# Two places for the side work of a convolution, and a third convolution on float32r halves

### Which function is being tuned?

```python
def gcn_conv(x, W, src, dst, n):            # layer 0, called twice
    h = x @ W
    norm = dinv[src] * dinv[dst]
    return segment_sum(h[src] * norm[:, None], dst, num_segments=n)
...
# layer 3: the same kind of convolution to 128 columns, then a small decoder
h = relu(gcn_conv(x, edge_index, W_conv, b_conv))
z = h @ W_lin + b_lin
d = relu(z @ W_dec1 + b_dec1)
out = d @ W_dec2 + b_dec2
...
x = _layernorm(x + L3(x))
```

### Which lines change?

In c1 and c2 the transposes of the previous block move from piece 1 to piece 3, and the product with the weights moves to piece 0 of the block after; VectorE's last step on a block moves with it. c3 gets halves of its 128-column table, made by VectorE ahead of the products, one float32r product for each half, a heavy-row path of its own with fetches by GpSimd, seven slots in place of nine, and an extra zero column behind each strip so that a product covers 126 columns per block. The identity products that add the node's own row now follow piece 0.

```diff
+TURN, MULTIPLY = 3, 0
...
-        if q == 1:
+        if q == TURN:
...
-        if q == 3:
+        if q == MULTIPLY:
...
-                        if d > 0:
+                        if d > 0 and q == TURN:
                             tail.pe(pe, q, d - 1, 1 - h, (d - 1) // 2)
+                        if d > 1 and q == MULTIPLY:
+                            tail.pe(pe, q, d - 2, h, (d - 2) // 2)
...
-                    if not isinstance(d, int) or d > 0:
-                        tail.dve(dve, d - 1, 1 - h, n - 1 + h)
+                    if not isinstance(d, int) or d > 1:
+                        tail.dve(dve, d - 2, h, n - 1)
...
-SET, SLOTS = 4, 9
+SET, SLOTS = 4, 7
...
+                pe.wait_ge(picked, 1)
+                for b in range(NB):
+                    ins = t_.matmul(pd[0:HEAVY, 0:H0], chosen[:, b, :], H[:, b, 0:H0], start=(b == 0), stop=(b == NB - 1))
+                ins.then_inc(gathered, 1)
...
-                    for m, d in enumerate(group):
-                        t_.matmul(po[0:H0, i % 2, m * P:m * P + P], H[:, d, 0:H0], k["ident"][0:P, 0:P], start=(m == 0), stop=False,
-                                  skip_group_check=True)
...
+                        if i == 0:
+                            pe.wait_ge(split, q + 1)
+                        if q == PIECES - 1:
+                            pe.wait_ge(compact, 1)
+                            pe.wait_ge(fetched[i % 2], 16 * sum(len(sets[n]) for n in range(i % 2, i + 1, 2)))
+                            t_.matmul(sums(i)[:, :, 0:P], heavy_rows[:, :], heavy[:, i % 2, 0:len(group), :],
+                                      start=False, stop=False, skip_group_check=True)
...
-                            ins = t_.matmul(po[0:H0, i % 2, 0:w], H[:, b, 0:H0], piece(n, group)[0:P, :, t * P:t * P + P],
-                                            start=False, stop=(b == NB - 1), skip_group_check=True)
+                            for half in range(2):
+                                ins = t_.matmul(sums(i), halves[:, b, H0 * half:H0 * half + H0],
+                                                piece(n, group)[0:P, :, t * P:t * P + P + 1].bitcast(fp32r),
+                                                start=(b == 0 and half == 0), stop=(b == NB - 1 and half == 1), skip_group_check=True)
...
+                        if q == 0:
+                            for m, d in enumerate(group):
+                                t_.matmul(sums(i)[:, m, 0:P], H[:, d, 0:H0], k["ident"][0:P, 0:P], start=False, stop=False,
+                                          skip_group_check=True)
...
+                act.wait_ge(gathered, 1)
+                nc.scalar.copy(heavy_rows[:, :], pd[0:HEAVY, 0:H0]).then_inc(compact, 1)
                 act.wait_ge(flipped, 1)
                 nc.scalar.copy(turned_row, pz[0:NB, 0:P]).then_inc(rowed, 1)
...
+                for q in range(PIECES):
+                    part = slice(PB * q, PB * q + PB)
+                    keep = k["keep"][:, part].unsqueeze(2).to_broadcast([P, PB, H0])
+                    chain(v.tensor_scalar(top[:, q % 2, :, :].bitcast(i32), H[:, part, 0:H0].bitcast(i32), TOP, None, ALU.bitwise_and))
+                    chain(v.tensor_tensor(halves[:, part, 0:H0], top[:, q % 2, :, :], keep, ALU.mult))
+                    chain(v.tensor_tensor(top[:, q % 2, :, :], H[:, part, 0:H0], keep, ALU.mult))
+                    v.tensor_tensor(halves[:, part, H0:2 * H0], top[:, q % 2, :, :], halves[:, part, 0:H0], ALU.subtract).then_inc(split, 1)
...
+                def gather(i):
+                    for m, d in enumerate(sets[i]):
+                        nc.gpsimd.indirect_dma_start(heavy[:, i % 2, m, :], None, count_rows,
+                                                     bass.IndirectOffsetOnAxis(k["heavy_at"][:, d:d + 1], 0)).then_inc(fetched[i % 2], 16)
+
+                gather(0)
+                gather(1)
...
                     pool.wait_ge(normed, i + 1)
...
+                    if i + 2 < len(sets):
+                        gather(i + 2)
```

More of the change, by code:

```diff
@@ L1592, in _ @@
                         ins.then_inc(used, 1)
-                        if d > 0:
+                        if d > 0 and q == TURN:
                             tail.pe(pe, q, d - 1, 1 - h, (d - 1) // 2)
-                for q in range(PIECES):
-                    tail.pe(pe, q, NB - 1, (NB - 1) % 2, NB // 2)
+                        if d > 1 and q == MULTIPLY:
+                            tail.pe(pe, q, d - 2, h, (d - 2) // 2)
+                tail.pe(pe, MULTIPLY, NB - 2, (NB - 2) % 2, (NB - 2) // 2)
+                tail.pe(pe, TURN, NB - 1, (NB - 1) % 2, NB // 2)
+                tail.pe(pe, MULTIPLY, NB - 1, (NB - 1) % 2, NB // 2)
             @block.scalar
@@ L1649, in _ @@
                 tail.dve_begin(dve)
-                blocks_of(dve, step)
-                tail.dve(dve, NB - 1, (NB - 1) % 2, NB // 2)
+                step(0, 0, 0)
+                step(1, 1, 0)
+                step(2, 0, 1)
+                with dve.Fori(1, (NB - 1) // 2) as i:
+                    step(2 * i + 1, 1, i)
+                    step(2 * i + 2, 0, i + 1)
+                for d in (NB - 2, NB - 1):
+                    tail.dve(dve, d, d % 2, d // 2)
             @block.gpsimd
@@ L1674, in phase_decode @@
         WIDE = PB * P
-        T = s.sb("T", [L, SLOTS, SET * WIDE])
+        T = s.sb("T", [L, SLOTS, SET, WIDE + 1])
+        halves, heavy_rows, heavy = s.sb("halves", [P, NB, 2 * H0], fp32r), s.sb("heavy_rows", [HEAVY, H0]), s.sb("heavy", [HEAVY, 2, SET, P])
+        chosen = scratch[:, 12:16, :].rearrange("p b n -> p (b n)")[:, 0:NB * HEAVY].rearrange("p (b j) -> p b j", j=HEAVY)
+        top = scratch[:, 16:16 + PB, :].rearrange("p b (h n) -> p h b n", n=H0)
         dinv_row = s.sb("dinv_row", [H0, NB * P])
@@ L1692, in phase_decode, with sums @@
         stored = [s.sem(f"stored{h}") for h in range(2)]
+        cleared, picked, gathered, compact, split = (s.sem(n) for n in ("cleared", "picked", "gathered", "compact", "split"))
+        fetched = k["fetched"]["c3"]
+        count_rows = k["counts"].rearrange("d p (b q) -> (d p b) q", q=P)
         def piece(n, ds_):
-            return T[:, n % SLOTS, 0:len(ds_) * WIDE].rearrange("p (d n) -> p d n", n=WIDE)
+            return T[:, n % SLOTS, 0:len(ds_), :]
+        def sums(i):
+            return po[0:H0, i % 2, 0:len(sets[i]) * (P + 1)].rearrange("p (d n) -> p d n", n=P + 1)
         with nc.Block() as block:
@@ L1704, in load @@
                         sp.wait_ge(used, n - SLOTS + 1)
-                    sp.dma_start(piece(n, group), k["counts"][group[0]:group[-1] + 1, :, q * WIDE:(q + 1) * WIDE]
+                    sp.dma_start(piece(n, group)[:, :, 0:WIDE], k["counts"][group[0]:group[-1] + 1, :, q * WIDE:(q + 1) * WIDE]
                                  .rearrange("d p n -> p d n")).then_inc(landed[n % SLOTS], 16)
@@ L1737, in _ @@
                 t_.transpose(pz[0:NB, 0:P], k["dinv"][:, :], k["ident"][0:P, 0:P]).then_inc(flipped, 1)
+                pe.wait_ge(picked, 1)
+                for b in range(NB):
+                    ins = t_.matmul(pd[0:HEAVY, 0:H0], chosen[:, b, :], H[:, b, 0:H0], start=(b == 0), stop=(b == NB - 1))
+                ins.then_inc(gathered, 1)
                 pe.wait_ge(rowed, 1)
                 pe.wait_ge(ready, 16 * 7)
+                pe.wait_ge(compact, 1)
+                pe.wait_ge(cleared, 1)
                 for i, group in enumerate(sets):
@@ L1802, in scale @@
                         dve.wait_ge(relued, i)
-                    v.tensor_tensor(xs[:, 0:w], po[0:H0, i % 2, 0:w], dinv_row[:, group[0] * P:group[0] * P + w], ALU.mult
+                    by_block = (lambda t: t.rearrange("p (d n) -> p d n", n=P))
+                    v.tensor_tensor(by_block(xs[:, 0:w]), sums(i)[:, :, 0:P], by_block(dinv_row[:, group[0] * P:group[0] * P + w]), ALU.mult
                                     ).then_inc(scaled, 1)
@@ L1828, in final @@
                     dve.wait_ge(normed, i + 1)
+                v.tensor_tensor(chosen, k["iota"][0:P, 0:HEAVY].unsqueeze(1).to_broadcast([P, NB, HEAVY]),
+                                k["rank"][:, :].unsqueeze(2).to_broadcast([P, NB, HEAVY]), ALU.is_equal).then_inc(picked, 1)
+                for q in range(PIECES):
[5 more added lines that the diff above has]
+                    v.tensor_tensor(halves[:, part, H0:2 * H0], top[:, q % 2, :, :], halves[:, part, 0:H0], ALU.subtract).then_inc(split, 1)
+                dve.wait_ge(split, PIECES)
+                dve.wait_ge(gathered, 1)
                 dve.wait_ge(ready, 16 * 7)
@@ L1839, in _ @@
             def _(pool):
+                nc.gpsimd.memset(T[:, :, :, WIDE:WIDE + 1], 0.0).then_inc(cleared, 1)
+                def gather(i):
[4 more added lines that the diff above has]
+                gather(1)
                 for i, group in enumerate(sets):
@@ L2444, in build_program @@
             "group_start": s.sb("group_start", [1, 32], i32),
```

(4 more changed lines are left out.)

### Where does the old version spend its time?

How to read it: one execution, slowest core, us unless ns; L and a number is a source line. 1 busy time by engine, 2 the same in 40 slices (tenths; PEclk the granted TensorE clock), 3 DMA queues, 4 the chain that set the end, 5 groups by cost and what they waited for, 6 DMA issues and landing times. The chain is left out here.

```text
span 4396.5 us, 86903 instructions
## 1 busy us (share of the span) xinstructions
PE 3378.8 (77%) x18418; PEld 2431.1 (55%) x18419; DVE 2740.1 (62%) x9353; ACT 1721.8 (39%) x5554; POOL 1120.2 (25%) x882
## 2 busy tenths in 40 slices
PE   5555557888888885998843335899997799998988
PEld 4333335777777774766532224777886344544444
DVE  7999999999998884233378886777665200001523
ACT  1555552334444552011178875777673000000110
POOL 1788888888886000100000000000000000000000
PEclk9999999999999997999955557999999899999999
DMA  2444433566768773756565553433331443542074
GB/s 103 110 114 111 113 98 88 151 176 199 213 208 257 273 282 103 212 170 174 150 195 183 180 163 118 149 120 125 96 106 36 151 152 108 198 134 56 0 279 132
DMA packets 437185, 657.95 MB, mean 150 GB/s; under 512 B 98332, under 2 KB 293367, under 8 KB 436962
## 3 DMA queue, kind: packets, MB, share of 16 engines
q1 hardware_dynamic: 354306, 526.63, 38.3%
q10 hardware_dynamic: 53040, 121.95, 7.6%
q0 software_dynamic: 29744, 8.16, 2.7%
HBM read 439.64 MB, written 216.02 MB: 149 GB/s over the span
## 5 line engine op out<-in xcount | busy, mean ns | idle before, releaser
L1007 POOL DMA_INDIRECT slots<-all_B,put_index x800 | 1052.1, 1315 | 342.9 <-issue 240.2
L1842 POOL DMA_DIRECT2D out_dram<-all_B x7 | 8.6, 1227 | 2178.9 <-DVE all_B L1826 2178.9
L770 DVE TENSOR_SCALAR put_hot<-all_iota_bf,put_words_in 128x125 bf16<-128x125 bf16 x2400 | 445.3, 313 | 3.3 <-DMA put_words_in<-slots 3.3
L2377 DVE TENSOR_TENSOR upd_pre<-upd_po,upd_bias 125x512 f32<-125x512 f32 x25 | 17.3, 691 | 622.2 <-PE upd_po L2308 622.2
L1253 ACT ACTIVATE lm_raised<-lm_hot,srt_words 128x125 f32<-128x125 bf16 x1200 | 360.4, 385 | 87.1 <-DVE lm_top L1168 64.0
L1288 PE MATMUL lm_ps<-lm_v,lm_node 125*128 x1220 | 170.1, 184 | 275.2 <-DVEq L1155 100.6
L981 PE MATMUL put_ps<-put_right_in,put_left_in 128*128 128x125 f32 x2380 | 340.2, 292 | 47.5 <-ACT put_left_in L840 45.7
L1952 PE MATMUL att_ps<-att_right,att_left 128*125 128x125 f32 x2380 | 319.3, 286 | 66.9 <-ACT att_right L1973 53.5
L981 PEld LDWEIGHTS put_ps<-put_right_in,put_left_in 128*128 128x128 f32 x2380 | 300.0, 200 | 72.2 <-ACT put_left_in L840 52.7
L1952 PEld LDWEIGHTS att_ps<-att_right,att_left 128*125 128x125 f32 x2380 | 286.5, 190 | 95.6 <-issue 81.7
L840 ACT CAST put_left_in<-put_hot 128x640 f32 (+1 forms) x238 | 173.7, 730 | 414.2 <-DVE put_hot L770 391.0
(11 more groups left out here) (381 smaller groups left out, 5774.0 us busy)
## 6 DMA issues: line engine op xcount, KB each, us to landing
c_T<-counts SPq DMA_DIRECT2D x255, 312.5 KB, 3.3
pair<-put_T ACTq DMA_DIRECT2D x125, 625.0 KB
hot<-put_hot SPq DMA_DIRECT2D x480, 160.0 KB
att_ring<-hot SPq DMA_DIRECT2D x240, 320.0 KB, 3.2
gio_T<-pair SPq DMA_DIRECT2D x60, 1250.0 KB, 5.9
all_A<-in_edge_attr_dram SPq DMA_DIRECT2D x100, 448.0 KB
lm_planes<-src_rows SPq DMA_DIRECT2D x123, 320.0 KB, 3.8
counts<-put_T ACTq DMA_DIRECT2D x125, 312.5 KB
```

What stands on the lines that cost most here:

```text
L770: ins = v.tensor_scalar(hot[:, h, t, c * S:c * S + P], k["iota_bf"][:, :], words_in[:, j, c, t:t + 1], None, ALU.is_equal)
L1007: nc.gpsimd.indirect_dma_start(slots, bass.IndirectOffsetOnAxis(index[:, C * g + j:C * g + j + 1], 0), stage[:, C * g + j, :], None).then_ ...
```

### How fast was the old version?

| What | Value |
|---|---|
| median of 3 runs | 4401.98 us (4400.11 to 4403.63) |
| the profiled execution | 4398.5 us, span 4396.5 us |
| PE busy | 3378.8 us, 77% |
| DVE busy | 2740.1 us, 62% |
| ACT busy | 1721.8 us, 39% |
| c1's count products | 1748.2 to about 1940 us |
| c2's count products | about 1963 to 2192.8 us |
| c3, from the first piece's issue to the last product with counts | 4198.1 to 4379.1 us |

### What did the forecast say?

TensorE was taken to bound all three convolutions. Covering its wait for VectorE's row takes 33 us off and the third convolution 40 us off, giving 4329 us, with 4310 to 4352 as the range.

### Did it help?

Faster: a run takes 2.0% less time than it did.

The kernel after takes 4309.83 us (median of 8 runs, 4304.88 to 4312.26) against 4399.77 us before (8 runs, 4395.55 to 4403.63): 0.9795 of the time, 95% interval 0.9784 to 0.9806, or 89.9 us off. The forecast was 4329 us, 4310 to 4352; the time lies 0.2 us under that range. The profiled execution took 4302.85 us, span 4300.8; PE was busy 3333.9 us (78%), DVE 2750.1 us (64%), ACT 1717.4 us (40%).

A forecast was written before the change was run, and what follows sets the result against it.

The forecast's parts named there:

- TensorE's wait for VectorE's new row: First two convolutions, mostly the second: transposes two pieces later cover the 38.1 us wait except at phase ends; 33 us off.
- the third convolution: Third convolution: float32r products need about 50 us less of TensorE, 10 us goes back; 40 us off.
- 50 us less of TensorE's products: Third convolution: 300 float32r products replace plain ones holding TensorE 132.4 us; with heavy products added, about 50 us less.
- 10 given back for transfers and for later scales at the start: Third convolution: a set needs near 20 us of transfers against 17 of TensorE; this and later scales cost 10 us.
- the long ones: Third convolution: 300 float32r products at 0.25 us each take 76 us on TensorE.
- the heavy ones: Third convolution: seven heavy products add an estimated 6 us on TensorE.
- the 50 short products of the last set: Third convolution, last set: its products stay short and take about even time.
- 344 GB/s as full: Third convolution: 210 GB/s at a DMA share of 0.61 means 344 GB/s fills the engines; a set takes near 20 us.
- The way to slower: Third convolution: strips fed no faster than 194 GB/s, 206 us for 40 MB, kernel 4410 us; chance of slower 0.02.

### Why was the prediction too cautious?

The forecast said 73 us off: 33 for TensorE's wait for VectorE's new row in the second convolution, 40 for the third convolution, and nothing for any stage outside the convolutions. Measured were 89.9 us, from three causes. The later transposes took away that wait (39 us). Float32r products made the third convolution 40 us shorter. And VectorE's loops, written out a little longer, made an unrelated loop later in the program about 9 us faster. So two steps failed: the wait was sized 6 us too small, and the stage put at nothing gave about 9. The forecast also started from 4401.98 us, the median of three runs of the kernel before, where eight gave 4399.77.

- **The wait, mechanism right, size too small.** I counted 33 us from a recorded wait of 38.1 us, less what the ends of the two phases keep. The ends keep 3.6 us. But 24 steps of the second convolution went from 223.0 to 184.1 us, 38.9 us off; the first gained 1.0. A step of the second was shortened by 1.62 us, while the idle time shown ahead of its transposes was near 1.37 us. So a pause costs more than its recorded idle time. Where there is no pause, the transposes start while the record of the products ahead of them still has 0.16 us to run; in a pause this tail is counted as busy. The step that failed is the size of this term, by 6 us. The profile of the kernel before held the better number: the first convolution, with the same products and no such wait within its steps, took 185.0 us for 24 steps, 38.0 less than the second. With the transposes only one piece later than before the kernel took 4308.67 us, so it is the wait and not the exact place that counts.
- **The third convolution, total right, terms not.** Its stage went from 198.4 to 158.3 us, 40.1 off as forecast. The sum was 50 us less of TensorE's products, and 10 given back for transfers and for later scales at the start. The count and heavy products take 96.3 us in place of 139.0, so 43 us less and not 50: the long ones take 78.3 us and not 76, the heavy ones 7.3 and not 6, and the 50 short products of the last set, which I called even, take 10.7 us where 6.6 stood. So some 3 us were given back and not 10; the two errors cancel, and that the total fits is luck. Transfers do bind, as said, but TensorE stands close beside them: the middle runs at 382 GB/s with a full share while TensorE is busy 76 of 77 us, and with half of its products left out the stage was only 3.1 us shorter (4305.78 us for the kernel). But I took 344 GB/s as full, which made a set near 20 us; it came to 18 or 19. Put in alone, this part took 46.0 us off, and its stage 153.7 us. The Trainium skill's page "DMA: Bandwidth & Descriptors", section Bandwidth, gives 341 GB/s for a 1 MB and 425 for a 16 MB transfer, issued by GpSimd. The trace stands between, at 382 to 399 with pieces of 1250 KB issued by SyncE; a piece landed 17.1 us (median) behind its issue, so several were in flight.
- **The clock, missing from the forecast.** In the whole change the granted clock falls to 0.50, 1.2 GHz, from about 4270 us on, behind a pause of TensorE of 1.5 us, and stays there to the end; ten short products took 2.09 to 2.58 us. In the third convolution's change alone the pause there was 1.3 us, the clock stayed at 1.00 until the last count product, and ten took 1.33 to 1.42 us, the 50 together 6.6. So without the fall the short products would have been even, as forecast. From first to last count record it is 125.5 us against 119.3. This agrees with the two halves of the change, 48.7 and 46.0 us alone, adding up to 5 us more than the whole, a difference within the noise of the times. What makes the clock fall in one and not in the other was not tried.
- **A stage that I did not count.** The forecast had no term outside the three convolutions. The look-up loop of the segment maximum takes 439.3 us before and 430.5 after. It is 430.7 with the convolutions' new schedule alone, 439.4 with the third convolution alone and 439.3 with the small tables moved alone, which rules out the place of those tables. With nothing but VectorE's loops of the first two convolutions written out longer, in the old order, it is 428.1 us and the kernel 4387.48 us in place of 4399.22, although the stage is entered at the same moment. So about 9 us of the change come from the form of VectorE's program ahead of that loop. The step that failed is that the forecast put this stage, whose code is unchanged, at nothing.
- **The way to slower did not come near.** I had named a third convolution fed no faster than 194 GB/s. Its middle ran at 382.

What the chip does in that loop is not settled. The gap ahead of one maximum, 0.14 us in a pass before and about 0.01 after, has no releaser in the trace. The Trainium skill's page "Runtime: NRT & Kernel Launch", section "Instruction fetch mechanics", says that an engine's program is streamed in blocks, and that a taken branch to a place outside what is held has to wait for a fetch. A loop's pace would then hang on where it lies in the program; that fits, but no row here shows such a fetch, and whether it is the place or something else about the longer program was not separated.

### What carries over to other kernels?

Put the consumer of a slow row behind enough independent products to cover the row's latency, and price the gain by the step's period against that of a like loop without the wait, not by the idle time shown. When one engine's work in a stage is cut, work out the transfers at the rate of a full share: past that point fewer products bring little, as 3 us of the stage for half of them shows here. After any edit to a loop, compare the stages that were not edited too; a few rows of program moved one by 9 to 11 us.

### What was not expected of the hardware?

Writing two passes of VectorE's loop out ahead of it, with no work added, made another loop, which starts 26 us behind the second convolution, 11.2 us faster (439.3 to 428.1 us). Two lines of a pass, from the timeline of the kernel before (start, length), and then of the kernel after:

```profile
2443.80 0.23 DVE L1161 TENSOR_SCALAR srt_words<-lm_z,lm_floor 128x10 f32 x1
2444.17 1.46 DVE L1170 TENSOR_TENSOR lm_top<-lm_top,lm_raised 128x1250 f32<-128x1250 f32 x1
```

```profile
2409.39 0.23 DVE L1161 TENSOR_SCALAR srt_words<-lm_z,lm_floor 128x10 f32 x1
2409.63 1.46 DVE L1170 TENSOR_TENSOR lm_top<-lm_top,lm_raised 128x1250 f32<-128x1250 f32 x1
```

The maximum starts 0.37 us behind the start of the line ahead of it before, and 0.24 after; 94 passes of 0.13 us are 12 us. In the kernel after, the idle time ahead of another line of the pass, L1148, grew from 17.0 to 20.9 us, so that 8.8 us were left. The other surprise is the granted clock over the last products of c3, 0.50 in the whole change and 1.00 with c3 changed alone, for the same products.
